# Ranking marks in a fused kernel: rows counted from an expert's end formed on VectorE, products of marks in the rounded format

## The chip, the cores and the metric

The kernel runs on one core of a Trainium2 chip. Its time is the device time of one execution in microseconds (us), the median of several runs. The engines are TensorE (PE in the profile, its weight loads PEld), VectorE (DVE), ScalarE (ACT), GpSimd (POOL) and SyncE (SP, which issues most of the transfers).

## What is computed

Four images (B = 4) of 512 rows are embedded by `einsum('bhid,oi,od->bho')` into rows of 256 numbers; 32 text rows are appended to each, which makes 544 rows. Layer norm, gated linear attention with 16 heads, and an output product follow, added to the rows. Then comes a second layer norm and a mixture of eight experts, of which each row takes the best two:

```
logits = jnp.clip(xf @ Wr, -CLAMP, CLAMP)
top_v, top_i = jax.lax.top_k(logits, K)
oh = experts[:, None] == jnp.arange(E)[None, :]
pos = jnp.sum(jnp.cumsum(oh.astype(jnp.int32), axis=0) * oh, axis=-1) - 1
kept = pos < cap
xe = jnp.zeros((E, cap + 1, D), x.dtype).at[experts, pos_safe].set(xf[tokens])[:, :cap]
h = jax.nn.silu(jnp.einsum('ecd,edf->ecf', xe, W1)) * jnp.einsum('ecd,edf->ecf', xe, W3)
ye = jnp.einsum('ecf,efd->ecd', h, W2)
out = jnp.zeros((T, D), x.dtype).at[tokens].add(wk[:, None] * yp)
```

The place of a row in its expert (`pos`) is a running count over all rows before it. Here it is called the rank, and this is what the change is about. E = 8 experts, a capacity of 680 rows each, D = 256, F = 1024.

## The kernel before

**Stages.** The attention part works tile by tile: each image has four tiles of 128 rows and one of 32. The steps of the four images overlap. The order of the steps on each engine is written out by hand in five lists (`PE_ORDER`, `ACT_ORDER` and so on); a name such as `rank.4@7` is step rank of round 4 with its result in PSUM cell 7. Steps wait for each other by semaphores, one for each engine and kind of step (`need(...)`). Behind the attention part stand the experts in a loop, with the weights split into two rounded parts and three products for each pair (`three`, line 1951 of the profile). Seven of the eight blocks of expert 0's first half are computed ahead, while the last rows are still being sorted (steps early_turn, early_up, early_split).

**Rounds.** The 20 tiles are ranked in six rounds: `ROUNDS = [(0, 5), (5, 10), (10, 13), (13, 15), (15, 18), (18, 20)]`. A round of n tiles has these steps:

- top2 (DVE, L1795 to L1804): marks in `taken`, 1.0 where a row takes an expert, n groups of 8 columns.
- limits (DVE, L1831 to L1847): the last allowed place for each mark, and the running count `cum`.
- rank (PE, L2224 to L2228): one product of `strict` (ones above the diagonal) with the marks, n - 1 products of `ones` with the marks, and one product of `ones` with `cum`, so n + 1 in all.
- weigh (DVE, L1870 to L1878): the two gate values.
- slots (DVE, L1890 to L1905): from the rank to the row of the table `xe_rows` that each row is written to.
- row_scatter (POOL, L1099): the write itself, two indirect transfers for a tile.

**Late rounds.** Image 3's last rows must not take the places that the early expert work reads. So in rounds 4 and 5 (`LATE`) a row beyond the first part is placed counting from the expert's end. For this PE forms a second rank, mirrored: another n + 1 products, with marks scaled by -2 (`late_taken`, L1831) and a count made from `late_base` (`late_cum`, L1845 and L1847). In the profile both live in sb_raw. Rank of round 4 or 5 waits for its own limits step besides top2.

**The order around the late rounds.** On PE: attn_out.3.3, rank.4, xn2_turn.3.3, xn2_turn.3.4, router.3.3, router.3.4, early_turn.1, early_turn.2, counts, early_turn.0, rank.5, early_up.0. On DVE: top2.4, limits.4, ln2_newton.3.1, weigh.4, slots.4, router.3.3, router.3.4, top2.5, limits.5, shift.5, early_turn.1, weigh.5, early_turn.2, early_turn.0, slots.5, counts. SP issues the three loads for the early turns once all rows of images 0 to 2 are written. xn2_turn (L2200) waits for ScalarE's ln2_apply (L1377), which waits for ln2_newton (L1506 to L1510).

**Constants.** GpSimd makes `ones`, `blocks`, `upper` and `strict` at the start (L944 to L955). PE begins with eight warming transposes (L2018), then multiplies `ones` with the token weights (L2022).

## Time and profile before

| | |
|---|---|
| median of 3 runs | 591.35 us |
| the runs | 590.81, 591.35, 595.16 us |
| span of the profiled execution, which is all that is known of its time | 591.0 us |
| PE busy | 566.8 us (96%), 4846 instructions |
| DVE busy | 377.3 us (64%) |
| ACT busy | 335.4 us (57%) |
| POOL busy | 343.1 us (58%) |
| mean granted TensorE clock | 0.973 of full |

Busy time is the time in which an engine works on at least one instruction. A timeline line has start, duration, engine, line of the kernel, operation, result <- operands, shape and count; several like instructions in a row are merged, and a bracket at the end tells how long the engine was idle before and who released it. PE's instructions are pipelined: their durations overlap, so the cost of a group is read from the start of one group to the start of the next. A product of plain 32-bit numbers stands in the trace as two records, one in the rounded format (F32R) as one. The attention part lasts until about 264 us, the experts from there to the end.

### The profile page before, as it was taken

How to read it: one execution, taken by the hardware profiler on the slowest of the kernel's cores; microseconds unless marked ns; L12 is line 12 of the kernel's file. 1: busy time of each engine (PE TensorE's matmuls, PEld its weight loads, DVE VectorE, ACT ScalarE, POOL GpSimd, SP SyncE). 2: the span in 40 equal slices, each digit the busy share in tenths (PEclk: the TensorE clock that was granted, in tenths of full speed). 3: DMA queues.
4: the chain of work that ended last, by engine and by line, in shares of the span. 5: the costliest groups of instructions: out<-in, count | busy, mean ns of one | idle time of the engine just before them, and what ended most of it. 6: DMA issues, size and time to landing. Idle time of an engine off the chain costs nothing.

```text
span 591.0 us, 13921 instructions
## 1 busy us (share of the span) xinstructions
PE 566.8 (96%) x4846; PEld 528.9 (89%) x4846; DVE 377.3 (64%) x1008; ACT 335.4 (57%) x892; POOL 343.1 (58%) x399
## 2 busy tenths in 40 slices
PE   8989999999899999779999999999999999999995
PEld 6988888888788867578999999999999999999995
DVE  4657866878667977765636739458377385583551
ACT  3788786557768865324627537356265374562540
POOL 8334414311867874552396759676776686777415
PEclk9999999999999999659999999999999999999999
DMA  7992402200302111224463650823715608323104
GB/s 269 250 298 78 153 10 67 102 20 19 130 28 73 61 49 39 76 85 138 153 149 87 192 115 12 260 31 83 206 15 188 115 6 264 33 65 78 19 2 48
DMA packets 44587, 60.09 MB, mean 102 GB/s; under 512 B 4529, under 2 KB 33137, under 8 KB 44530
## 3 DMA queue, kind: packets, MB, share of 16 engines
q1 hardware_dynamic: 36850, 49.50, 27.0%
q0 software_dynamic: 7680, 9.86, 9.9%
q8 instruction: 31, 0.51, 0.4%
q14 instruction: 26, 0.21, 0.1%
HBM read 41.30 MB, written 18.05 MB: 100 GB/s over the span
## 4 chain that ended last, share of the span: by engine, by line
PE 91%; DVE 5%; issue 2%; ACT 1%; POOL 0%; ACTq 0%; POOLq 0%; DVEq 0%
PE ps L1951 48%; PE ps L1998 15%; PE ps L2192 3%; PE ps L2178 3%; PE ps L2137 3%; PE ps L1993 3%; PE ps L2173 2%; PE ps L2086 2%; PE ps L2185 1%; PE ps L2207 1%; PE ps L1972 1%; PE ps L2153 1%; PE ps L2226 1%; PE ps L2200 1%; PE ps L2103 1%
## 5 line engine op out<-in xcount | busy, mean ns | idle before, releaser
L1951 PE MATMUL ps<-sb_xe_hi,sb_rounded 128*128 128x256 f32 (+1 forms) x1024 | 206.0, 296 | 0.0
L1951 PEld LDWEIGHTS ps<-sb_xe_hi,sb_rounded 128*128 128x128 f32 x1024 | 165.9, 190 | 0.0
L1951 PE MATMUL ps<-sb_xe_lo,sb_rounded 128*128 128x320 f32 (+1 forms) x512 | 151.4, 296 | 0.0
L1951 PEld LDWEIGHTS ps<-sb_xe_lo,sb_rounded 128*128 128x128 f32 x512 | 97.1, 190 | 0.0
L1998 PE MATMUL ps<-sb_rounded,sb_h_hi 128*128 128x256 f32 x512 | 94.2, 285 | 0.0
L1461 DVE TENSOR_TENSOR sb_dec<-ps,sb_gate 128x256 f32<-128x256 f32 (+1 forms) x121 | 55.2, 456 | 54.5 <-ACT sb_gate L1165 51.4
L1165 ACT ACTIVATE sb_gate<-ps 128x256 f32<-128x256 f32 (+1 forms) x121 | 49.2, 407 | 66.2 <-PE ps L1951 65.4
L999 POOL DMA_INDIRECT out_rows<-sb_att,sb_s_token x40 | 61.8, 1545 | 29.1 <-DVE sb_att L1472 22.6
L1998 PEld LDWEIGHTS ps<-sb_rounded,sb_h_hi 128*128 128x128 f32 x512 | 78.3, 188 | 0.0
L1491 DVE TENSOR_TENSOR sb_h_lo<-sb_dec,sb_h_hi 128x256 fp32r<-128x256 f32 x128 | 69.6, 544 | 4.2 <-ACT sb_h_hi L1426 3.8
L1998 PE MATMUL ps<-sb_rounded,sb_h_lo 128*128 128x256 f32 x256 | 71.9, 281 | 0.0
L1020 POOL TENSOR_TENSOR sb_rounded<-sb_x_in,sb_rounded 128x256 fp32r<-128x256 f32 x64 | 50.3, 835 | 28.4 <-ACT sb_rounded L1132 28.4
L1020 POOL TENSOR_TENSOR sb_rounded<-sb_raw,sb_rounded 128x256 fp32r<-128x256 f32 x64 | 49.8, 799 | 23.2 <-ACT sb_rounded L1132 23.0
L1472 DVE TENSOR_SCALAR sb_att<-ps,sb_s_gate 128x256 f32<-128x256 f32 x40 | 19.4, 484 | 67.2 <-PE ps L1998 65.3
L1099 POOL DMA_INDIRECT xe_rows<-sb_xr,sb_slot_of x40 | 39.2, 981 | 28.4 <-issue 18.0
L1156 ACT ACTIVATE sb_xe_hi<-ps 128x256 fp32r<-128x256 f32 (+1 forms) x37 | 13.3, 361 | 72.9 <-PE ps L1972 72.9
L1173 ACT ACTIVATE sb_h_hi<-sb_dec 128x256 fp32r<-128x256 f32 (+1 forms) x121 | 52.8, 437 | 0.9
L723 POOL TENSOR_TENSOR sb_rounded<-sb_x_in,sb_rounded 128x512 fp32r<-128x512 f32 x18 | 24.2, 1344 | 42.0 <-ACT sb_rounded L1205 42.0
L1998 PEld LDWEIGHTS ps<-sb_rounded,sb_h_lo 128*128 128x128 f32 x256 | 48.1, 188 | 0.0
L1951 PE MATMUL ps<-sb_xn_hi,sb_rounded 128*128 128x272 f32 x192 | 42.6, 299 | 1.9 <-DVE sb_gk L1706 1.9
L1951 PE MATMUL ps<-sb_rounded 128*128 128x256 f32 x336 | 43.4, 285 | 0.7 <-issue 0.7
L1951 PEld LDWEIGHTS ps<-sb_rounded 128*128 128x128 f32 x336 | 41.2, 191 | 1.1 <-issue 1.0
(226 smaller groups left out, 1143.3 us busy)
## 6 DMA issues: line engine op xcount, KB each, us to landing
sb_raw<-in_L_ffn_W SPq DMA_DIRECT2D x16, 512.0 KB, 5.9
sb_x_in<-in_L_ffn_W SPq DMA_DIRECT2D x16, 512.0 KB, 4.4
sb_x_in<-in_x SPq DMA_DIRECT2D x14, 512.0 KB, 3.9
xe_rows<-sb_xr SPq DMA_DIRECT2D x3, 1457.5 KB, 13.3
sb_att<-xe_rows SPq DMA_DIRECT2D x32, 132.5 KB, 2.2
sb_xn<-in_L_ffn_W SPq DMA_DIRECT2D x8, 512.0 KB, 4.2
sb_h<-in_L_ffn_W SPq DMA_DIRECT2D x8, 512.0 KB, 4.9
out_rows<-sb_h SPq DMA_DIRECT2D x16, 128.0 KB, 1.7
```

What stands on the lines that cost most here:

```text
L723: return eng.tensor_tensor(xt_lo[:, n % 2, four, :], x_in[:, n % 2, 4 * q * P:4 * (q + 1) * P].rearrange("p (k t) -> p k t", k=4), xt_hi[: ...
L999: pool.indirect_dma_start(out_rows, bass.IndirectOffsetOnAxis(ap=s_token[0:r, n:n + 1], axis=0), ye[0:r, n, :], None, compute_op=ALU.add). ...
L1020: ins = pool.tensor_tensor(w13[:, f, w, 1, :, :], raw[:, w, :, cols], w13[:, f, w, 0, :, :].bitcast(F32), ALU.subtract)
L1099: pool.indirect_dma_start(xe_rows, bass.IndirectOffsetOnAxis(ap=slot_of[0:CH[c], k, g:g + 1], axis=0), xr[0:CH[c], b % 2, c, :], None).the ...
L1165: made(act.activation(gate_flat[:, ex.scratch(f, half)], ps[2 * ex.lane(f, half)][:, 0:width], ACT.Silu), "act", s)
L1173: made(act.activation(h_hi[half][:, f, lift:lift + width], dec_flat[:, ex.scratch(f, half)], ACT.Copy), "act", s)
L1461: made(dve.tensor_tensor(dec_flat[:, cols], ps[2 * ex.lane(f, half) + 1][:, 0:width], gate_flat[:, cols], ALU.mult), "dve", s)
L1472: made(dve.tensor_scalar(ye[0:r, n, :], ps[BANK[s]][0:r, 0:D], s_gate[0:r, n:n + 1], None, ALU.mult), "dve", s)
L1491: ins = dve.tensor_tensor(low[:, f, a0:a1], dec_flat[:, at + a0:at + a1], h_hi[half][:, f, lift + a0:lift + a1].bitcast(F32), ALU.subtract)
L1951: ins = pe.matmul(out_ap, lhs, rhs, start=(first and i == 0), stop=(last and i == n - 1))
L1993: ins = pe.matmul(ps[BANK[s]][:, 0:D], h_hi[0][:, f, 0:2 * r], w2s[:, f, ww, :], start=(f == 0 and ww == 0), stop=(f == FT - 1 and ww == 1))
L1998: ins = pe.matmul(ps[BANK[s]][0:r, 0:D], hh[:, f, ho:ho + r], w2s[:, f, ww, :], start=(f == 0 and i == 0), stop=(f == FT - 1 and i == 2))
```

## The change

- The second set of products in rounds 4 and 5 is gone, and with it `late_taken` and `late_cum`. In round 4 PE forms once the product of `ones` with `late_base` (8 columns, L2221 of the new kernel). In slots.4 DVE copies it to SBUF (L1886), and in both rounds it forms the mirrored rank in PSUM from the rank by one operation, -2 times the rank plus that total (L1888).
- `taken`, `strict` and `ones` are held in the rounded format F32R (0 and 1 are exact in it), and the products of marks use it. The product with `cum`, whose numbers are larger, stays in plain 32-bit. It now comes first in the round.
- Rank no longer waits for the limits step of its own round.
- limits loses the scaled marks (L1831) in rounds 4 and 5 and `late_cum` (L1847) in rounds 3 and 4.
- At the start GpSimd fills `upper` with 1.0 and copies it to `ones` with a conversion.

The diff, cut to its core:

```
-        strict = sb("strict", [P, P])
-        ones = sb("ones", [P, P])
+        strict_exact = sb("strict", [P, P], F32R)
+        ones_exact = sb("ones", [P, P], F32R)
+        ones = ones_exact[:, :].bitcast(F32)
...
-        taken = sb("taken", [P, TM * E])
+        taken = sb("taken", [P, TM * E], F32R)
...
-            link(pool.memset(ones[:, :], 1.0))
+            link(pool.memset(upper[:, :], 1.0))
+            link(pool.tensor_copy(ones_exact[:, :], upper[:, :]))
...
-                    if r in LATE or r + 1 in LATE:
+                    if r in LATE or r + 1 == LATE[0]:
...
-                    if r in LATE:
-                        dve.tensor_scalar(late_taken[:, 0:n * E], taken[:, 0:n * E], -2.0, None,
-                                          ALU.mult).then_inc(chain["dve"], 1)
-                        link.n += 1
...
-                    if r + 1 in LATE:
+                    if r + 1 == LATE[0]:
                         link(ins)
-                        if r + 1 == LATE[0]:
-                            link(dve.scalar_tensor_tensor(late_base, row_end[:, 1, :], 1.0 / P, cum[:, r + 1, :],
-                                                          ALU.mult, ALU.add))
-                        ins = dve.scalar_tensor_tensor(late_cum[r + 1], cum[:, r + 1, :], -2.0, late_base, ALU.mult, ALU.add)
+                        ins = dve.scalar_tensor_tensor(late_base, row_end[:, 1, :], 1.0 / P, cum[:, r + 1, :],
+                                                       ALU.mult, ALU.add)
...
                     if at[0] in LATE:
+                        if at[0] == LATE[0]:
+                            link(dve.tensor_copy(late_total, half_bank(("rank", at[0]))[:, 2 * n * E:(2 * n + 1) * E]))
+                        mirrored = half_bank(("rank", at[0]))[:, n * E:2 * n * E].rearrange("p (c e) -> p c e", e=E)
+                        link(dve.scalar_tensor_tensor(mirrored, rank.rearrange("p (c e) -> p c e", e=E), -2.0,
+                                                      late_total.rearrange("p (a e) -> p a e", a=1).to_broadcast([P, n, E]),
+                                                      ALU.mult, ALU.add))
...
-                    ways = [(taken, cum[:, r, :])]
-                    if r in LATE:
-                        need("dve", "limits", r)
-                        ways.append((late_taken, late_cum[r]))
-                    for k, (marks, earlier) in enumerate(ways):
...
+                    if r == LATE[0]:
+                        pe.matmul(bank[:, 2 * n * E:(2 * n + 1) * E], ones[:, :], late_base, start=True, stop=True)
+                    to = bank[:, 0:n * E]
+                    pe.matmul(to.rearrange("p (c e) -> p c e", e=E), ones[:, :],
+                              cum[:, r, :].rearrange("p (a e) -> p a e", a=1).to_broadcast([P, n, E]),
+                              start=True, stop=False, skip_group_check=True)
+                    for m in range(1, n):
+                        pe.matmul(to[:, m * E:n * E], ones_exact[:, :], taken[:, 0:(n - m) * E], start=False, stop=False,
+                                  skip_group_check=True)
+                    ins = pe.matmul(to, strict_exact[:, :], taken[:, 0:n * E], start=False, stop=True, skip_group_check=True)
```

On TensorE, round 4 is now five products instead of eight. Before, with the transposes of image 3's last tiles behind it:

```order
L2224 MATMUL ps<-sb_taken,sb_strict 128x24 [waits dve_limits,dve_top2,dve_attn_out]
L2226 MATMUL ps<-sb_taken,sb_ones 128x16
L2226 MATMUL ps<-sb_taken,sb_ones 128x8
L2228 MATMUL ps<-sb_cum,sb_ones 128x24
L2224 MATMUL ps<-sb_raw,sb_strict 128x24
L2226 MATMUL ps<-sb_raw,sb_ones 128x16
L2226 MATMUL ps<-sb_raw,sb_ones 128x8
L2228 MATMUL ps<-sb_raw,sb_ones 128x24
L2200 MATMUL ps<-sb_ident,sb_xr 128x128 [waits dve_router,act_ln2_apply]
```

The same place in the changed kernel:

```order
L2221 MATMUL ps<-sb_raw,sb_ones 128x8 [waits dve_limits,dve_top2,dve_attn_out]
L2223 MATMUL ps<-sb_cum,sb_ones 128x24
L2227 MATMUL ps<-sb_taken,sb_ones 128x16
L2227 MATMUL ps<-sb_taken,sb_ones 128x8
L2229 MATMUL ps<-sb_taken,sb_strict 128x24
L2202 MATMUL ps<-sb_ident,sb_xr 128x128 [waits dve_router,act_ln2_apply]
```

The wait named dve_limits now means the limits step of round 3, not of round 4. Round 5 goes from six products to three in the same way.

On VectorE, the end of top2.4, then limits.4 and the start of ln2_newton.3.1 (L1506), before:

```order
L1804 SCALAR_TENSOR_TENSOR sb_taken<-sb_raw,sb_valid 128x24 [waits dve_chain]
L1831 TENSOR_SCALAR sb_raw<-sb_taken 128x24 [waits dve_top2]
L1835 TENSOR_TENSOR sb_raw<-sb_taken,sb_row_end 128x48
L1840 TENSOR_REDUCE sb_found<-sb_taken 128x8
L1841 TENSOR_TENSOR sb_cum<-sb_cum,sb_found 128x8 [waits dve_chain]
L1847 SCALAR_TENSOR_TENSOR sb_raw<-sb_cum,sb_raw 128x8 [waits dve_chain]
L1506 TENSOR_TENSOR sb_y<-sb_y 128x2 [waits act_ln2_apply,pool_ln2_apply,act_ln2_rsqrt]
```

And in the changed kernel, where two operations are gone from this place:

```order
L1806 SCALAR_TENSOR_TENSOR sb_taken<-sb_raw,sb_valid 128x24 [waits dve_chain]
L1833 TENSOR_TENSOR sb_raw<-sb_taken,sb_row_end 128x48 [waits dve_top2]
L1838 TENSOR_REDUCE sb_found<-sb_taken 128x8
L1839 TENSOR_TENSOR sb_cum<-sb_cum,sb_found 128x8 [waits dve_chain]
L1508 TENSOR_TENSOR sb_y<-sb_y 128x2 [waits act_ln2_apply,pool_ln2_apply,act_ln2_rsqrt]
```

## Rows read from the trace of the kernel before

**Rows 1.** The page: the span, TensorE's busy time, the chain that ended last by engine

```profile
span 591.0 us, 13921 instructions
...
PE 566.8 (96%) x4846; PEld 528.9 (89%) x4846; DVE 377.3 (64%) x1008; ACT 335.4 (57%) x892; POOL 343.1 (58%) x399
...
PE 91%; DVE 5%; issue 2%; ACT 1%; POOL 0%; ACTq 0%; POOLq 0%; DVEq 0%
```

**Rows 2.** Busy time by stretch: engines in order, granted clock, DMA share, GB/s

```profile
200.00:230.00 30.00, 28.42 (x337) 21.35 (x335) 23.64 (x70) 21.03 (x50) 21.08 (x31) 0.94 0.13 41
...
222.00:224.00 2.00, 2.00 (x26) 1.34 (x27) 1.85 (x7) 0.54 (x3) 0.00 (x0) 0.50 0.07 19
...
242.00:244.00 2.00, 2.00 (x8) 1.45 (x9) 0.87 (x5) 0.34 (x1) 1.70 (x2) 0.50 0.37 136
...
268.00:270.00 2.00, 2.00 (x14) 2.00 (x13) 0.88 (x3) 0.91 (x2) 1.55 (x2) 0.90 0.12 34
```

**Rows 3.** Timeline of PE, rounds 0 and 2 and their followers: start, duration, operation

```profile
143.45 0.37 PE L2224 MATMUL ps<-sb_taken,sb_strict 128*128 128x40 f32 x2
...
144.76 1.44 PE L1951 MATMUL ps<-sb_rounded 128*128 128x256 f32 x10
...
229.86 0.40 PE L2224 MATMUL ps<-sb_taken,sb_strict 128*128 128x24 f32 x2
...
230.77 0.68 PE L2185 MATMUL ps<-sb_sq,sb_blocks 128*128 128x256 f32 x2
```

**Rows 4.** Timeline of PE, rounds 3, 4 and 5 and their followers

```profile
241.71 0.45 PE L2224 MATMUL ps<-sb_taken,sb_strict 128*128 128x16 f32 x2
...
242.95 1.92 PE L2192 MATMUL ps<-sb_wo,sb_og 128*32 128x256 f32 x4
...
252.74 0.59 PE L2224 MATMUL ps<-sb_taken,sb_strict 128*128 128x24 f32 x2 [4.16 <-DVE sb_raw L1847]
...
256.14 1.01 PE L2200 MATMUL ps<-sb_ident,sb_xr 128*128 128x128 f32 x4
...
261.95 0.61 PE L2224 MATMUL ps<-sb_taken,sb_strict 128*128 128x16 f32 x2
...
264.53 0.61 PE L1951 MATMUL ps<-sb_xe_hi,sb_rounded 128*128 128x320 f32 x1
```

**Rows 5.** Weight loads of plain operands (tile view), rounded ones (page: busy us, mean ns)

```profile
L2226 PEld LDWEIGHTS ps<-sb_taken,sb_ones x28: 191/192/333, 143.6 to 262.5; 128*128 128x128 f32 x28
...
L1951 PEld LDWEIGHTS ps<-sb_xe_hi,sb_rounded 128*128 128x128 f32 x1024 | 165.9, 190 | 0.0
```

**Rows 6.** Timeline of DVE in rounds 4 and 5

```profile
251.54 0.18 DVE L1804 SCALAR_TENSOR_TENSOR sb_taken<-sb_raw,sb_valid 128x24 f32<-128x24 f32 x1
...
252.43 0.17 DVE L1847 SCALAR_TENSOR_TENSOR sb_raw<-sb_cum,sb_raw 128x8 f32<-128x8 f32 x1
...
253.32 0.16 DVE L1510 SCALAR_TENSOR_TENSOR sb_nmr<-sb_mv,sb_rstd 128x2 f32<-128x2 f32 x1
...
261.43 0.42 DVE L1911 TENSOR_TENSOR sb_xe_lo<-ps,sb_xe_hi 128x256 fp32r<-128x256 f32 x1
...
262.73 0.61 DVE L1911 TENSOR_TENSOR sb_xe_lo<-ps,sb_xe_hi 128x256 fp32r<-128x256 f32 x2
```

**Rows 7.** Timeline of ACT: last normalisations and the first early turn

```profile
253.52 1.09 ACT L1377 ACTIVATE sb_xr<-sb_h,sb_nmr,sb_rstd 128x256 f32<-128x256 f32 x2 [3.13 <-DVE sb_nmr L1510]
...
259.99 0.38 ACT L1406 ACTIVATE sb_xe_hi<-ps 128x256 fp32r<-128x256 f32 x1 [2.57 <-PE ps L2240]
```

**Rows 8.** Timeline of PE between rounds 4 and 5

```profile
259.26 1.11 PE L2240 MATMUL ps<-sb_ident,sb_raw 128*128 128x128 f32 x4 [0.58 <-DMA sb_raw<-xe_rows]
...
261.37 0.25 PE L2234 MATMUL ps<-sb_cum,sb_ones 128*1 128x8 f32 x4 [0.99 <-DVE sb_cum L1841]
```

**Rows 9.** Timeline at the start: constants on POOL, first product with ones

```profile
3.09 0.13 POOL L950 MEMSET sb_mv<- 128x40 f32 x1
...
3.65 3.78 PE L2022 MATMUL ps<-sb_att,sb_ones 1*128 1x256 f32 x8
```

More of the change, by code:

```diff
@@ L570, in fusion_kernel @@
         late = raw13[:, 1024:2048]
-        late_below, late_taken = late[:, 0:2 * TM * E], late[:, 2 * TM * E:3 * TM * E]
-        late_cum = {r: late[:, 512 + E * i:512 + E * (i + 1)] for i, r in enumerate(LATE)}
+        taken_read = taken[:, :].bitcast(F32)
+        late_below, late_total = late[:, 0:2 * TM * E], late[:, 512:512 + E]
         late_base = late[:, 768:768 + E]
@@ L954, in _ @@
                                pattern=[[1, P]], channel_multiplier=-1).then_inc(consts, 1)
-            pool.affine_select(out=strict[:, :], in_=ones[:, :], compare_op=ALU.is_gt, fill=0.0, base=0,
+            pool.affine_select(out=strict_exact[:, :], in_=ones[:, :], compare_op=ALU.is_gt, fill=0.0, base=0,
                                pattern=[[1, P]], channel_multiplier=-1).then_inc(consts, 1)
@@ L1827, in _ @@
                             need("pool", "w13_split", f)
-                    mine = taken[:, 0:n * E].rearrange("p (a c e) -> p a c e", a=1, e=E)
+                    mine = taken_read[:, 0:n * E].rearrange("p (a c e) -> p a c e", a=1, e=E)
                     ways = 2 if r in LATE else 1
-                    if r in LATE:
-                        dve.tensor_scalar(late_taken[:, 0:n * E], taken[:, 0:n * E], -2.0, None,
-                                          ALU.mult).then_inc(chain["dve"], 1)
-                        link.n += 1
                     limit = late_below if r in LATE else below
@@ L1873, in _ @@
                     exps, total = shifted[:, 0:n, :], gates[:, 1, 0:n]
-                    link(dve.tensor_tensor(exps, exps, taken[:, 0:n * E].rearrange("p (c e) -> p c e", e=E), ALU.mult))
+                    link(dve.tensor_tensor(exps, exps, taken_read[:, 0:n * E].rearrange("p (c e) -> p c e", e=E), ALU.mult))
                     link(dve.tensor_reduce(total, exps, AX.X, ALU.add))
@@ L2217, in _ @@
                         need.once(consts, CONSTS)
-                    ways = [(taken, cum[:, r, :])]
-                    if r in LATE:
-                        need("dve", "limits", r)
-                        ways.append((late_taken, late_cum[r]))
-                    for k, (marks, earlier) in enumerate(ways):
-                        to = bank[:, k * n * E:(k + 1) * n * E]
-                        pe.matmul(to, strict[:, :], marks[:, 0:n * E], start=True, stop=False, skip_group_check=True)
-                        for m in range(1, n):
-                            pe.matmul(to[:, m * E:n * E], ones[:, :], marks[:, 0:(n - m) * E], start=False, stop=False,
-                                      skip_group_check=True)
-                        ins = pe.matmul(to.rearrange("p (c e) -> p c e", e=E), ones[:, :],
-                                        earlier.rearrange("p (a e) -> p a e", a=1).to_broadcast([P, n, E]),
-                                        start=False, stop=True, skip_group_check=True)
+                    if r == LATE[0]:
[8 more added lines that the diff above has]
+                    ins = pe.matmul(to, strict_exact[:, :], taken[:, 0:n * E], start=False, stop=True, skip_group_check=True)
                 elif kind == "counts":
```

2 lines of the change are left out of this document (1 added, 1 removed).

## The prediction

> **What bounds the kernel now.** I read four views. First the page: TensorE is busy for 566.8 of 591.0 us, and the chain that ended last runs 91% over TensorE [rows 1]. So the first question is how much TensorE time the change takes out, and the second whether that time becomes idle time. Then the stretches: late in the attention part the granted clock is at half, 1.2 instead of 2.4 GHz. It is so in 222 to 224 us, and again in 242 to 244 us, and it comes back only in 268 to 270 us (0.90 over those two) [rows 2]. A product before 268 us therefore costs double. Then TensorE's timeline around the rounds [rows 3, 4, 8], and last DVE and ACT in rounds 4 and 5, because there TensorE waits: 4.16 us for the limits step of round 4 [rows 4], 0.58 us for a transfer and 0.99 us for the running count [rows 8].
>
> **What one product costs.** At full clock round 0 has six products between 143.45 and 144.76 us, 0.218 each; round 2 has four in 0.91 us, 0.228 each [rows 3]. At half clock round 3 has three in 1.24 us, round 4 eight in 3.40, round 5 six in 2.58: 0.41 to 0.43 each [rows 4]. They have 8 to 40 columns and cost the same, so it is the weight load of 128 columns that is paid. A plain product is two records in the trace, a rounded one is one. The load of one record takes 191 to 192 ns with plain operands at full clock and 190 ns on average with rounded ones [rows 5]. I conclude that a rounded product of few columns costs one record: half a plain one, 0.11 us at full and 0.21 us at half clock. No row shows a rounded product of few columns. The bounds are 0 (nothing but what hides) and the plain product's own 0.22 or 0.43 us; I take the middle because the load durations speak for it.
>
> The Trainium skill, page "TensorE: Matmul & The Clock Gate", section "Weight-path perf modes — Fast Weight Load (FWL) and DoubleRow", says that 128 weights that are not FP32 are loaded in a fast mode, measured at about twice the speed. If F32R counted as not FP32, a rounded product would cost half as much again, and some 0.7 us more would be saved at full clock and as much at half. The two equal load durations speak against it: the wide rounded products do not show such a faster load.
>
> **The change part by part, on TensorE.**
> - Rounds 0 and 1: five products of marks each, 5 x 0.11 = 0.55 us each. Round 2: three, 0.33 us. Together 1.4 us at full clock.
> - Round 3: two products, 2 x 0.21 = 0.42 us.
> - Round 4: eight plain products (3.40 us) become two plain and three rounded: 2 x 0.425 + 3 x 0.21 = 1.5 us.
> - Round 5: six (2.58 us) become one plain and two rounded: 0.85 us.
>
> That is 1.4 + 0.4 + 1.9 + 1.7 = 5.4 us of TensorE time. It is not the gain; the late part has other limits.
>
> **Rounds 0 to 2.** Between 200 and 230 us TensorE is busy for 28.42 of 30 us [rows 2]. Most of the 1.4 us should pass on, but some stretches in between end in waits for DVE, which has its own work there. Bounds 0 and 1.4; I take 0.9, as the chain is 91% TensorE [rows 1] but in the last 30 us less than that.
>
> **The late stretch, step by step.** First without the 0.42 us of round 3.
> 1. Rank 4 waits for the marks alone (and for limits 3, long done). Marks are written at 251.54 + 0.18 = 251.72 us [rows 6]; with the 0.14 us from DVE's last write (252.43 + 0.17) to TensorE's start at 252.74 [rows 4, 6] it starts at 251.86, 0.9 us earlier, and ends at about 253.35.
> 2. The next step, xn2_turn.3.3, needs ACT's normalisation, which starts at 253.52 [rows 7], right after DVE's Newton steps end at 253.48 [rows 6]. Limits 4 loses two small operations, together 0.3 us (one shows 0.17 and each chained one some 0.2 [rows 6]). ACT starts at 253.2, its first half of 1.09 us ends at 253.8, and TensorE starts at 253.9 instead of 256.14 [rows 4]: 2.2 us earlier. TensorE idles for 0.5 us ahead of it.
> 3. Routers, top2.5 and limits.5 follow 2.2 us earlier, and limits.5 is 0.1 shorter. So the count would be ready for TensorE at 259.0 instead of 261.37 [rows 8].
> 4. But the early turns stand ahead of the counts, and they wait for a transfer until 259.26 [rows 8]. It hangs on the scatters of images 0 to 2 and does not hang on rank 4. **Here the gain is cut.** Turns, counts and early_turn.0 run until 260.7, rank 5 until 261.6.
> 5. early_up.0, the first dense step, needs DVE's low parts of all three early turns. ACT ends the first at 259.99 + 0.38 = 260.37 [rows 7]; DVE, no longer behind, takes it at 260.4 instead of 261.43, and with the same 1.91 us from there to the end of the last (262.73 + 0.61) [rows 6] it is done at 262.3. TensorE starts early_up.0 at 262.45 instead of 264.53 [rows 4]: 2.1 us earlier.
> 6. Round 3's 0.42 us lies ahead of the output product at 242.95 [rows 4], of the routers behind it and so of slots.3 and the scatters that the transfer waits for. It moves all of this: 2.5 us in all.
>
> Slots.4 gains two operations and slots.5 one, some 0.2 us each by the small operations [rows 6]. Slots.4 is covered: its rank is ready 3 us earlier and the next thing on DVE waits for the routers. If that cover were gone it costs 0.4 us. Slots.5 delays the last scatters and the choice of the cut, but these move 2.5 us earlier with the rest. On GpSimd one conversion of 128x128 is added ahead of all constants, about 0.3 us. The first constants that TensorE waits for are done by 3.09 + 0.13 = 3.22 us, and TensorE starts on `ones` at 3.65 [rows 9]; 0.3 us fit in the gap. Bounds 0 and 0.3 us; I take 0.
>
> **The clock.** After 264.53 TensorE runs dense and gets its full clock back at about 268.1 us. If it comes back at the same delay after early_up.0, nothing is added. If it comes back at the same instant, 2.5 us more are at half clock, which gives 1.25 us back. If half of the slow stretch is spared, the gain is 1 to 2 us larger. I take 0, and keep -1.3 and +1.8 for the range.
>
> **Sum.** 0.9 + 2.5 = 3.4 us. 591.0 - 3.4 = 587.6 us against the profiled execution's span, the only time that is known of it. The median of the runs is 0.35 above that, so I predict **588.0 us**. 1% is 5.9 us, about what a measurement tells from no change.
>
> **Rivals.**
> - *Forecast, 58%.* Its own range is 586.3 to 589.8: late part 1.2 to 3.8, early rounds 0.4 to 1.4.
> - *Idle time, 14%.* The saved time turns into waits: rounds 0 to 2 give nothing since DVE sets the pace there, and early_up.0 starts only 1 us earlier, as the early loads or DVE's turns hold it. For it: the three waits named above all end on others. Against it: steps 1 to 5 run over DVE and ACT work that moves too. 591.35 - 1.0 = 590.3 us.
> - *The rounded product costs as much as the plain one, 8%.* Then the format does nothing. Rank 5 takes 3 x 0.43 = 1.3 us and ends at 262.0, still ahead of 262.3, so the late 2.1 us stay: 589.2 us.
> - *The clock is spared, 9%.* TensorE was idle for 4.16 us ahead of rank 4 and less afterwards. With everything earlier, the fall at 242 us may come later or the return sooner. The two output products and routers from 242.95 to 248.6 at full clock give 2.8 us, the start of early_up another 1.8: 588.0 - 4.6 = 583.4 us.
> - *Slower: the clock stays down longer, 11%.* The removed products leave TensorE with idle time exactly where it is at half clock: 0.5 us ahead of xn2_turn.3.3, some 2.5 us ahead of the early turns, 0.8 us ahead of early_up.0. If full clock comes back later than now, or drops once more as in 222 to 224 us, each us of TensorE work at half clock costs 0.5 us. It decides from 6.8 us of additional slow work, where the gain of 3.4 us is gone. With 10 us: 588.0 + 5.0 = 593.0 us. Over 1% slower would need some 19 us. The Trainium skill, page "TensorE: Matmul & The Clock Gate", section "Part 1: The HAM clock gate (the "warmup" mystery)", says that half clock is the default and activity lifts it; by that rule a thinner stretch is likelier to stay slow, which is this rival. The trace agrees in so far as the return at 268 us comes inside the first dense stretch [rows 2, 4].
>
> The range of 585.0 to 592.0 us takes in the forecast, the idle time, the format and a part of both clock cases. Faster by over 1% (under 585.4): 10%, nearly all from the spared clock. Slower by over 1%: 3%. Within 1%: 87%.
>
> **What would show it.** Rank 0 in about 0.8 us; rank 4 starting less than 0.2 us after the marks, and taking 1.5 us; idle time ahead of the early turns with a transfer as its releaser; early_up.0 some 3 us earlier counted from the start, 2.5 counted from round 3. Wrong would be: weight loads of rounded marks that cost double; the early loads landing earlier than TensorE asks, which would make the gain larger; a longer or additional stretch at half clock, to be read first.

## The result

The changed kernel takes 590.56 us, the median of 22 runs (588.57 to 595.11). The kernel before, on the same chips, takes 594.73 us (22 runs, 590.34 to 598.51; one more far out at 902.28 is among them). The ratio is **0.9947, with an interval of 0.9931 to 0.9963**: 3.1 us faster (2.2 to 4.1), and no difference by the bound of 1%. The ratio is not that of the two medians, which differ by 4.2 us; the means, without the one far out, differ by 3.3. The forecast was 588.0 us and 3.35 us faster than the median then known. So the change was sized well and the time was 2.6 us too low. The kernel before had shown three runs and a profile from the low half of its own spread.

One execution of each kernel cannot show a gain of 3 us in its span, because executions of one kernel differ by more. So 199 executions of this study were put together, by kernel, each with its span and its mean granted clock. Within a kernel, the span grows by 0.65 us (error 0.03) for each us of clock lost (span times one minus the mean clock; two us at half clock are one us lost), and 0.9 us of scatter remain. Below, "at equal clock" means a difference after this correction. It has two limits. If a change itself shortens the time at half clock, the correction takes that part of its gain away. And the kernel before alone differs at equal clock by up to 0.9 us between the three chips used, so less than 1 us between kernels from different chips is not told from nothing.

### The profile page after: what moved, and what is told of

The parts are those of the page before. It is cut to its first block, busy times and chain, and to the rows that moved or that the text cites. A ratio compares the mean times of both kernels' runs of the same rounds, so it can differ in the third digit from the quotient of the medians.

```text
span 589.3 us, 13856 instructions
## 1 busy us (share of the span) xinstructions
PE 562.3 (95%) x4814; PEld 524.6 (89%) x4814; DVE 380.8 (65%) x1007; ACT 335.2 (57%) x892; POOL 344.0 (58%) x400
## 4 chain that ended last, share of the span: by engine, by line
PE 86%; DVE 6%; issue 2%; POOL 2%; ACT 2%; DMA 1%; SPq 0%; ACTq 0%; DVEq 0%; POOLq 0%
PE ps L1953 47%; PE ps L2000 15%; PE ps L2194 3%; PE ps L2180 3%; PE ps L2139 3%; PE ps L1995 3%; PE ps L2175 2%; PE ps L2088 1%; PE ps L1974 1%; PE ps L2209 1%; PE ps L2155 1%; PE ps L2187 1%; POOL xe_rows L1101 1%; DVE sb_gk L1601 1%; PE ps L2202 1%
## 5 line engine op out<-in xcount | busy, mean ns | idle before, releaser
L1493 DVE TENSOR_TENSOR sb_h_lo<-sb_dec,sb_h_hi 128x256 fp32r<-128x256 f32 x128 | 71.4, 558 | 4.2 <-ACT sb_h_hi L1428 3.8
L1953 PE MATMUL ps<-sb_xn_hi,sb_rounded 128*128 128x272 f32 x192 | 44.0, 307 | 1.8 <-DVE sb_gk L1708 1.8
```

Source lines behind the costliest of these rows:

```text
L1493: ins = dve.tensor_tensor(low[:, f, a0:a1], dec_flat[:, at + a0:at + a1], h_hi[half][:, f, lift + a0:lift + a1].bitcast(F32), ALU.subtract)
L1953: ins = pe.matmul(out_ap, lhs, rhs, start=(first and i == 0), stop=(last and i == n - 1))
```

## The profile after

The page of the changed kernel: span, busy times, chain by engine.

```profile
span 589.3 us, 13856 instructions
...
PE 562.3 (95%) x4814; PEld 524.6 (89%) x4814; DVE 380.8 (65%) x1007; ACT 335.2 (57%) x892; POOL 344.0 (58%) x400
...
PE 86%; DVE 6%; issue 2%; POOL 2%; ACT 2%; DMA 1%; SPq 0%; ACTq 0%; DVEq 0%; POOLq 0%
```

Against [rows 1], TensorE is busy for 4.5 us less, and the span is 1.7 us shorter. Read round by round, the six rounds take some 5.4 us less, as forecast; the busy time of the span also holds what the clock did elsewhere. The chain runs less over TensorE and more over POOL, ACT and a transfer.

TensorE in round 0 of the changed kernel (start, duration, operation):

```profile
144.55 0.37 PE L2223 MATMUL ps<-sb_cum,sb_ones 128*128 128x40 f32 x2
144.75 0.59 PE L2227 MATMUL ps<-sb_taken,sb_ones 128*128 128x32 f32 x4
145.19 0.27 PE L2229 MATMUL ps<-sb_taken,sb_strict 128*128 128x40 f32 x1
145.31 1.45 PE L1953 MATMUL ps<-sb_rounded 128*128 128x256 f32 x10
```

Four rounded products start at 144.75 and the next at 145.19: 0.11 us each, half of the plain 0.218 [rows 3]. The round takes 0.76 us instead of 1.31. The weight loads of the rounded products with `ones` (shortest, median and longest in ns) take what the plain ones took, at half their number, 14 instead of 28 [rows 5]:

```profile
L2227 PEld LDWEIGHTS ps<-sb_taken,sb_ones x14: 191/192/333, 144.7 to 262.0; 128*128 128x128 f32 x14
```

TensorE in the late rounds. Brackets give the idle time before, and its releaser:

```profile
243.43 0.45 PE L2223 MATMUL ps<-sb_cum,sb_ones 128*128 128x16 f32 x2
...
253.10 0.56 PE L2221 MATMUL ps<-sb_raw,sb_ones 128*128 128x8 f32 x2 [3.25 <-issue]
...
253.94 0.57 PE L2227 MATMUL ps<-sb_taken,sb_ones 128*128 128x16 f32 x2
254.37 0.37 PE L2229 MATMUL ps<-sb_taken,sb_strict 128*128 128x24 f32 x1
255.23 1.01 PE L2202 MATMUL ps<-sb_ident,sb_xr 128*128 128x128 f32 x4 [0.50 <-issue]
...
259.98 1.11 PE L2239 MATMUL ps<-sb_ident,sb_raw 128*128 128x128 f32 x4 [2.22 <-DMA sb_raw<-xe_rows]
...
261.61 0.61 PE L2223 MATMUL ps<-sb_cum,sb_ones 128*128 128x16 f32 x2
...
263.15 0.61 PE L1953 MATMUL ps<-sb_xe_hi,sb_rounded 128*128 128x320 f32 x1 [0.52 <-issue]
```

Round 3 starts 1.7 us later than before, counted from the start of the span. That is the front of the program in this execution: the clock drops once more there (see below), and TensorE waits 0.93 us for VectorE at 233.19 us, ahead of an output product, where no other trace has such a wait. So the late part is counted from round 3's start, 243.43 here and 241.71 before [rows 4, 8]:

| us after round 3's start | before | after | gain | forecast |
|---|---|---|---|---|
| rank 4 | 11.03 | 9.67 | 1.36 | 1.3 |
| xn2_turn.3.3 | 14.43 | 11.80 | 2.63 | 2.6 |
| early_turn.1 | 17.55 | 16.55 | 1.00 | 0.4 |
| early_up.0 | 22.82 | 19.72 | 3.10 | 2.5 |

A second profile of the changed kernel (c_after, below) has 19.62 in the last line. In both kernels the clock was at half from round 3's start on.

VectorE at the three places where TensorE waits for it, same kernel:

```profile
252.82 0.18 DVE L1806 SCALAR_TENSOR_TENSOR sb_taken<-sb_raw,sb_valid 128x24 fp32r<-128x24 f32 x1
...
260.10 0.17 DVE L1839 TENSOR_TENSOR sb_cum<-sb_cum,sb_found 128x8 f32<-128x8 f32 x1
261.12 0.42 DVE L1913 TENSOR_TENSOR sb_xe_lo<-ps,sb_xe_hi 128x256 fp32r<-128x256 f32 x1 [0.56 <-ACT sb_xe_hi L1408]
...
262.44 0.61 DVE L1913 TENSOR_TENSOR sb_xe_lo<-ps,sb_xe_hi 128x256 fp32r<-128x256 f32 x2
```

Rank 4 starts 0.10 us after the marks are written (253.00). The running count is ready at 260.27, and TensorE asks for it at 261.03, so the wait of 0.99 us [rows 8] is gone. VectorE now stands idle until ACT has the first early turn, and needs 1.93 us from there to the end of the last (1.91 before [rows 6]).

The extra 0.6 us at early_turn.1 comes from the transfer. The last scatter of image 2 (POOL) and the three loads that SP issues, before:

```profile
253.03 0.86 POOL L1099 DMA_INDIRECT xe_rows<-sb_xr,sb_slot_of  x1 [0.31 <-issue]
...
255.69 1.58 SPq L917 DMA_DIRECT2D sb_raw<-xe_rows  x3
```

and after:

```profile
254.31 0.86 POOL L1101 DMA_INDIRECT xe_rows<-sb_xr,sb_slot_of  x1 [0.30 <-issue]
...
256.55 1.58 SPq L918 DMA_DIRECT2D sb_raw<-xe_rows  x3
```

From round 3's start to the end of that scatter it is 12.18 us before and 11.74 after: 0.44 earlier, round 3's own saving. From there to the loads it is 1.80 and 1.38 us, from the loads to TensorE 3.57 and 3.43. These last 0.56 us are the extra gain. The larger part of it goes with the mirrored rank, not with the format: from the scatter's end to the loads it is 1.80, 1.90 and 1.72 us in the three kernels that form both sets on TensorE (before, and e1 and e7 below), and 1.37 to 1.39 in the other eleven. Why the scatter is seen as landed sooner there, no run shows.

**The clock.** Stretches of the changed kernel (length; busy time of PE, PEld, DVE, ACT, POOL; granted clock, DMA share, GB/s):

```profile
44.00:46.00 2.00, 1.92 (x10) 1.92 (x11) 1.94 (x8) 1.98 (x5) 1.10 (x2) 0.62 0.35 126
...
208.00:210.00 2.00, 1.55 (x5) 1.18 (x4) 1.53 (x6) 1.50 (x6) 1.08 (x2) 0.58 0.06 12
...
222.00:224.00 2.00, 2.00 (x27) 1.55 (x25) 1.39 (x6) 1.39 (x4) 0.19 (x1) 1.00 0.72 239
...
242.00:244.00 2.00, 1.94 (x12) 1.97 (x12) 1.76 (x14) 1.11 (x3) 1.47 (x2) 0.62 0.32 117
...
266.00:268.00 2.00, 2.00 (x14) 2.00 (x14) 0.49 (x1) 0.81 (x2) 1.60 (x2) 0.91 0.30 93
```

The late stretch at half clock lasts from 242.5 to 266.4 us, 23.9 us instead of 27.3 (241.1 to 268.4). This is not the change's doing alone, as e6 and g1, which are made from the changed kernel, have 27.3 us again. The drop at 222 to 224 [rows 2] is gone, and there are new ones at 44 and at 208 us. The sum is 30.7 us in both profiles. c_after has drops at 208 and at 221 and none at 44. So the earlier drops belong to the execution, and they move everything behind them.

## The experiments

Times are medians. Ratios are against the kernel before on the same chips. The last column is one trace each, and it holds luck of the clock: in the traces of e2 and g2 round 3 still ran at full clock, which alone makes the number smaller.

| kernel | runs | us | ratio, interval | at equal clock, us | round 3 to early_up.0 |
|---|---|---|---|---|---|
| before | 69 | 593.9 to 594.8 | 1 | 0 | 22.82 |
| the change | 22 | 590.56 | 0.9947 (0.9931 to 0.9963) | -2.5 ± 0.2 | 19.72 |
| c_after | 12 | 591.57 | 0.9960 (0.9932 to 0.9988) | -2.4 ± 0.3 | 19.62 |
| e1_format_only | 12 | 593.49 | 0.9982 (0.9956 to 1.0007) | -1.1 ± 0.3 | 20.81 |
| e2_mirror_only | 12 | 590.27 | 0.9954 (0.9930 to 0.9977) | -2.2 ± 0.3 | 18.99 |
| e3_own_limits | 12 | 591.07 | 0.9957 (0.9930 to 0.9983) | -3.1 ± 0.3 | 19.75 |
| e6_turns_first | 8 | 590.20 | 0.9915 (0.9884 to 0.9946) | -3.5 ± 0.3 | 19.02 |
| g1_round1_plain | 12 | 590.88 | 0.9939 (0.9916 to 0.9962) | -2.7 ± 0.3 | 19.73 |
| e7_dose_early | 6 | 602.12 | 1.0122 (1.0090 to 1.0155) | +5.9 ± 0.4 | 22.83 |
| e5_fill_rank4 | 7 | 590.86 | 0.9932 (0.9902 to 0.9961) | | |
| e4_fill | 6 | 589.23 | 0.9907 (0.9872 to 0.9942) | | 19.66 |
| g2_og_dve | 8 | 590.80 | 0.9939 (0.9908 to 0.9970) | -3.3 ± 0.3 | 18.72 |
| g3_og_turns | 7 | 590.70 | 0.9922 (0.9893 to 0.9951) | -4.0 ± 0.4 | 18.91 |
| g4_og_turns_fill | 6 | 586.55 | 0.9858 (0.9830 to 0.9885) | | 18.86 |

Kernels with filling products have no value at equal clock, as the clock is what they change. c_after is the changed kernel once more, for its spread.

> The changed kernel once more, beside the others on the same chip, as the base for those made from it: ratio 0.9931 to 0.9963 as in its first comparison, and the stretches at half clock at other places than in its first profile, except the one from about rank 3 to the early work, which both theories expect each time.

**e1_format_only: the rounded format alone.** Both sets of products stay, both in the format (`taken` holds both sets of marks), and so do the wait for the round's own limits and the small operations of limits.

Against the kernel before:

```
-        late_below, late_taken = late[:, 0:2 * TM * E], late[:, 2 * TM * E:3 * TM * E]
+        taken_read = taken[:, :].bitcast(F32)
+        late_below, late_taken = late[:, 0:2 * TM * E], taken[:, 3 * E:6 * E]
...
-                        pe.matmul(to, strict[:, :], marks[:, 0:n * E], start=True, stop=False, skip_group_check=True)
+                        pe.matmul(to, strict_exact[:, :], marks[:, 0:n * E], start=True, stop=False, skip_group_check=True)
```

> The kernel before with the format alone: taken, strict and ones in the rounded format, the two sets of products and all waits as before. Theory (the late gain comes from the removed set and from DVE, the early gain from the format): the stretch from rank 0's first record to the first record behind it falls from 1.31 to 0.77 us; round 4 from 3.40 to 2 x 0.425 + 6 x 0.21 = 2.1 us, round 5 from 2.58 to 1.7 us. early_up.0 starts only about 0.9 us earlier than before, counted from rank 3. Total 0.9 early and 0.9 + 0.4 late, some 2 us, ratio 0.9965. Rival (the format is all of it): ratio 0.9947, the changed kernel's.

TensorE of e1:

```profile
254.33 0.36 PE L2227 MATMUL ps<-sb_taken,sb_strict 128*128 128x24 f32 x1 [4.17 <-DVE sb_raw L1850]
...
261.05 1.11 PE L2243 MATMUL ps<-sb_ident,sb_raw 128*128 128x128 f32 x4 [2.06 <-DMA sb_raw<-xe_rows]
...
264.40 0.61 PE L1954 MATMUL ps<-sb_xe_hi,sb_rounded 128*128 128x320 f32 x1
```

The old wait of 4.17 us ahead of rank 4 is back, and still 2.0 of the 3.1 late us are there in this trace, where 0.9 was expected. Up to early_turn.1 it gains only 0.1. Then rank 5 is 1.72 us long instead of 2.58, and the count's wait of 0.99 us is gone. Over its runs the whole gives only 1.1 us, at equal clock and by the ratio, which includes 1. Why the runs show less than the one trace stays open.

**e2_mirror_only: the mirrored rank from VectorE, all products plain.**

```
-        taken = sb("taken", [P, TM * E], F32R)
+        taken = sb("taken", [P, TM * E])
```

and the same for `strict` and `ones`.

> The changed kernel with all products plain: the mirrored rank by DVE, no wait for the own limits step. Theory: rank 0 takes 1.31 us as before; round 4 five products at 0.425 = 2.1 us, which ends before ACT's normalisation plus lag by 0 to 0.1 us, so that xn2_turn.3.3 starts nearly as in the changed kernel; round 5 takes 1.3 us and ends with DVE's early turns. early_up.0 starts 2.1 to 2.7 us earlier than before counted from rank 3. Total about 2.3 us, ratio 0.996. Rival (the format is all of it): ratio 1.000.

It has nearly the whole gain: 0.9954 beside 0.9947. After minus e2 is -0.3 us (error 0.3) at equal clock. Its early_up.0 comes 18.99 us after round 3, even sooner than in the changed kernel, because the clock fell later in this execution: it was at full during round 3, whose products cost half, and in the output product behind it. That stretch of e2, columns as above:

```profile
242.00:244.00 2.00, 2.00 (x17) 1.76 (x18) 1.80 (x13) 0.88 (x3) 1.66 (x2) 1.00 0.37 136
```

From rank 4 to early_up.0 it is 10.02 us, as in the changed kernel (10.05). So what the format adds on top of the mirrored rank is not told from nothing.

**e3_own_limits: rank waits for its own limits again.**

```
-                    if r:
+                    if r in LATE:
+                        need("dve", "limits", r)
+                    elif r:
                         need("dve", "limits", r - 1)
```

> The changed kernel, but rank waits in rounds 4 and 5 for the limits step of its own round again. Theory: rank 4 starts 0.4 to 0.6 us later, its end is still at about the start of xn2_turn.3.3, which waits for ACT and moves by 0.1 us or less; ahead of rank 5 the limits step is long done. The same time as the changed kernel within 0.2 us. Rival (the wait of 4.16 us was what held the kernel): 0.5 us longer.

TensorE of e3 at rank 4 and at the step behind it:

```profile
252.93 0.56 PE L2223 MATMUL ps<-sb_raw,sb_ones 128*128 128x8 f32 x2 [3.83 <-DVE sb_cum L1839]
...
254.41 1.04 PE L2202 MATMUL ps<-sb_ident,sb_xr 128*128 128x128 f32 x4
```

Rank 4 waits 3.83 us instead of 3.25. The 0.50 us of idle time ahead of xn2_turn.3.3 is gone, and xn2_turn.3.3 comes 11.73 us after round 3 (11.80 without the wait). So with the round down to five products the wait that the change takes away is worth nothing: ACT's normalisation holds the next step anyway. At equal clock e3 is 0.6 us ahead of the change, with an error of 0.3. The half microsecond that the rival expected it to lose is not there.

**e6_turns_first: VectorE takes the three early turns before weigh.5.**

```
-shift.5 early_turn.1 weigh.5 early_turn.2 early_turn.0 slots.5
+shift.5 early_turn.1 early_turn.2 early_turn.0 weigh.5 slots.5
```

> The changed kernel with one step moved on DVE: weigh.5 behind early_turn.2 and early_turn.0 instead of ahead of them. Theory (step 5: early_up.0 is held by DVE's early turns, and these by weigh.5): DVE ends the turns at about ACT's end of the last plus 0.3 us, TensorE starts early_up.0 right behind rank 5, 0.5 us earlier than in the changed kernel; total 0.5 us less, which the interval hardly shows. Rival (something else releases early_up.0): no earlier start.

TensorE of e6, the end of rank 5 and early_up.0:

```profile
261.60 0.61 PE L2223 MATMUL ps<-sb_cum,sb_ones 128*128 128x16 f32 x2
...
262.26 0.36 PE L2229 MATMUL ps<-sb_taken,sb_strict 128*128 128x16 f32 x1
262.48 0.61 PE L1953 MATMUL ps<-sb_xe_hi,sb_rounded 128*128 128x320 f32 x1
```

The idle 0.52 us ahead of early_up.0 is gone. From rank 5's start it comes after 0.88 us instead of 1.54. It shows step 5: VectorE's turns set early_up.0 in the changed kernel. What it is worth is less clear. At the expert loop this trace is no earlier, 35.50 us after round 3 beside 35.03 and 35.46 in the two profiles of the change, as the clock stayed at half until 268.2 us. Over its runs e6 is 1.0 us (error 0.4) ahead of the change at equal clock.

**e7_dose_early: the kernel before, with the products of marks of rounds 0 to 2 formed two more times**, into columns that nobody reads. That is 26 plain products more at full clock, 5.7 us.

```
+                        for _ in range(2 if r < 3 else 0):
+                            pe.matmul(bank[:, 128:128 + n * E], strict[:, :], marks[:, 0:n * E], start=True, stop=True)
```

and the products of `ones` in the same way.

> The kernel before with each product of marks of rounds 0, 1 and 2 formed three times (the two additional results are read by nobody): 26 more plain products at 0.218, 5.7 us of TensorE time. Theory (most of the time of these rounds passes on, 0.9 of 1.4 us in the forecast): 3.7 to 5.7 us longer, ratio 1.006 to 1.010. Rival (it is hidden, DVE sets the pace there): under 1 us, ratio below 1.002.

It is 1.2% slower, 5.9 us at equal clock. By the ratio it is 7.3 us, more than the theory's 5.7; its mean clock is lower too (0.966 beside 0.972), which no expectation had. So time that is **added** here passes on in full by the corrected total. Its one trace does not show this place by place: of 2.2 us added in round 0 only 0.9 are seen at rank 1 (37.99 us from rank 0, 37.09 before). And it doesn't say that time taken out passes on:

**g1_round1_plain: the changed kernel, with round 1 in plain format.**

```
+                    plain = r == 1
+                    o, s, tk = [t[:, :].bitcast(F32) if plain else t for t in (ones_exact, strict_exact, taken)]
```

> The changed kernel with the products of marks of round 1 plain again (1.26 us instead of 0.76). Where rank 1 is rounded, all seven traces have a wait of TensorE of 0.45 us for POOL's sb_og at about 208 us, right behind one of 0.97 us, and half clock at 208 to 214 us; where rank 1 is plain, none of three has either. Theory (the 0.5 us that round 1 saves ends in that wait and brings the clock down there): the wait is gone, full clock at 208 to 214 us, from rank 1 to rank 2 about 1 us less than the 49.5 us of the changed kernel, and the total 0.5 to 1 us less. Rival (chance in when the clock falls): the half clock stays there, and the total is 0.5 us more.

TensorE at rank 1 and at the output product behind it. Before:

```profile
180.54 0.31 PE L2224 MATMUL ps<-sb_taken,sb_strict 128*128 128x40 f32 x2
...
207.54 0.41 PE L2185 MATMUL ps<-sb_sq,sb_blocks 128*128 128x64 f32 x2 [1.01 <-DVE sb_gk L1706]
207.94 1.10 PE L2192 MATMUL ps<-sb_wo,sb_og 128*128 128x256 f32 x4
```

After, rounded:

```profile
181.12 0.31 PE L2223 MATMUL ps<-sb_cum,sb_ones 128*128 128x40 f32 x2
...
208.50 2.05 PE L2194 MATMUL ps<-sb_wo,sb_og 128*128 128x256 f32 x4 [0.45 <-POOL sb_og L1077]
```

g1, plain in this round only:

```profile
181.64 0.31 PE L2223 MATMUL ps<-sb_cum,sb_ones 128*128 128x40 f32 x2
...
209.03 1.10 PE L2194 MATMUL ps<-sb_wo,sb_og 128*128 128x256 f32 x4
```

From rank 1 to this product it is 27.40, 27.38 and 27.39 us. The 0.5 us that round 1 saves become a wait of 0.45 us for GpSimd. The wait is absent in before, e2 and g1, and it stands in every kernel whose round 1 is rounded. I had also thought that this wait brings the clock down at 208 us. That falls: g1 lacks the wait and has the drop all the same, at 210 to 214 us, and its time is that of the change.

**Filling the idle time, e4_fill and e5_fill_rank4.** Products of constants, 512 columns each, whose results nobody reads, stand ahead of steps that wait:

```
+FILL = {('router', 3, 0): 6, ('rank', 4): 13, ('xn2_turn', 3, 3): 5, ('early_turn', 1): 10, ('early_up', 0): 3}
...
+                for _ in range(FILL.get(step, 0)):
+                    pe.matmul(ps[3].rearrange("p (a t) -> p a t", a=4), ones_exact[:, :],
+                              strict_exact[:, :].rearrange("p (a t) -> p a t", a=1).to_broadcast([P, 4, P]),
+                              start=True, stop=True)
```

e5 has only the 13 ahead of rank 4.

> The changed kernel with additional products of two constant tiles (512 columns, rounded, result in PSUM bank 3 that nobody reads) while TensorE waits: 6 ahead of router.3.0, 13 ahead of rank 4, 5 ahead of xn2_turn.3.3, 10 ahead of early_turn.1, 3 ahead of early_up.0. Theory (the late stretch is at half clock because TensorE idles there, and this costs 2.8 us for the output products and routers and 1.8 us in the early work): the granted clock stays full from rank 3 on, early_up.0 starts about 3 us earlier, the stretch behind it saves 1.5 us: 4 to 5 us less than the changed kernel, ratio to the kernel before 0.986 to 0.988. Rival (the clock falls whatever TensorE does, or the filling is itself in the way): half clock as before, each filling product costs 0.43 us and 5 to 8 us are added, ratio 1.003 to 1.008.

> As the kernel with all fillings, but only the 13 ahead of rank 4. The clock has fallen by then (at about rank 3), so at half clock they take 5.5 us against a wait of 3.3 us: rank 4 starts 2 us later. Theory: full clock comes back while they run or at their end, so that all behind it, early_up.0's start included, runs at full clock; the two about cancel, ratio 0.990 to 0.997. Rival (only work ahead of the fall helps): half clock until 268 us, 2 us longer than the changed kernel.

TensorE of e4 at attn_out.3.3 and the early turns:

```profile
246.67 2.04 PE L2199 MATMUL ps<-sb_wo,sb_og 128*128 128x256 f32 x4 [1.19 <-POOL sb_og L1078]
...
259.74 0.66 PE L2244 MATMUL ps<-sb_ident,sb_raw 128*128 128x128 f32 x4 [1.38 <-DMA sb_raw<-xe_rows]
...
262.66 0.39 PE L1954 MATMUL ps<-sb_xe_hi,sb_rounded 128*128 128x320 f32 x1
...
276.51 0.63 PE L1975 MATMUL ps<-sb_ident,sb_att 128*128 128x128 f32 x4 [1.38 <-DVE sb_dec L1930]
```

The last line is the first step of the expert loop. In the changed kernel it is

```profile
278.46 0.63 PE L1974 MATMUL ps<-sb_ident,sb_att 128*128 128x128 f32 x4 [1.38 <-DVE sb_dec L1929]
```

Two stretches of e4, columns as above:

```profile
246.00:250.00 4.00, 3.33 (x9) 2.73 (x10) 2.40 (x12) 0.22 (x1) 3.23 (x4) 0.57 0.28 103
250.00:264.00 14.00, 11.92 (x70) 9.04 (x69) 10.83 (x61) 4.39 (x11) 8.11 (x10) 1.00 0.32 101
```

The clock is at full from 250 to 264 us, where the changed kernel has half, and over its six runs the mean granted clock is 0.988 instead of 0.973. Yet early_up.0 is not earlier (19.66 us after round 3), because the transfer still lands when it does, and a new wait of 1.19 us for POOL's `og` stands ahead of attn_out.3.3. The gain of 1.5 us against the changed kernel in the span (587.7 to 589.2, means) matches the first expert stretch at full clock: from early_up.0 to the expert loop it takes 13.85 us instead of 15.31. It is short of the 4 to 5 us that the theory had. e5 fills one of five places, and the clock falls again at 257.8 us; no gain.

**g2, g3, g4: the next holders taken away.** g2 forms `og` of tile 3.3 on VectorE, to free POOL's queue for the scatters. g3 is g2 with e6's order. g4 is g3 with filling products at four places.

```
-top2.3 weigh.3 og.3.4 limits.3 router.3.0 mix.3.3 attn_out.3.4
+top2.3 weigh.3 og.3.4 limits.3 router.3.0 mix.3.3 og.3.3 attn_out.3.4
...
-w2_split.6 og.3.1 w2_split.7 scores.3.3 state.3.3 ln2_apply.3.0 row_scatter.10 row_scatter.12 og.3.3 row_scatter.11
+w2_split.6 og.3.1 w2_split.7 scores.3.3 state.3.3 ln2_apply.3.0 row_scatter.10 row_scatter.12 row_scatter.11
```

and in g4 alone

```
+FILL = {('router', 3, 0): 6, ('rank', 4): 12, ('xn2_turn', 3, 3): 4, ('early_turn', 1): 11}
```

> The changed kernel with og.3.3 (0.74 us on POOL, in the midst of the row scatters) moved to DVE behind mix.3.3. Theory (the early turns are held by the transfer, the transfer by the last scatters of image 2, and these by POOL's queue): the scatters of round 3 end 0.3 to 0.7 us earlier, the early loads land as much earlier, and early_up.0 starts 0.3 to 0.7 us earlier counted from rank 3. Rival (POOL has slack, slots.3 releases the last scatters): nothing moves.

> Both moves: og.3.3 on DVE and the early turns ahead of weigh.5. Theory: 0.6 us from the turns and up to 0.5 us from the transfer, early_up.0 at 18.3 to 19.0 us from rank 3 against 19.7 in the changed kernel; ratio 0.990 to 0.994. Rival: only the turns count, 19.0 us.

> The kernel with both moves and fillings that fit the waits at full clock (products of constant tiles, 512 columns, read by nobody): 6 ahead of router.3.0, 12 ahead of rank 4, 4 ahead of xn2_turn.3.3, 11 ahead of early_turn.1. In the kernel with the first fillings TensorE waited 1.19 us for POOL's og.3.3 ahead of attn_out.3.3, and the clock fell there. Theory: that wait is gone, the clock stays full from rank 3 through the early work, attn_out.3.3 follows at once, early_up.0 starts 18 us after rank 3 and the first expert's turns 13.9 us later: 3 us less than the kernel with both moves and no fillings, ratio 0.985 to 0.988. Rival (POOL's chain of scatters holds the transfer, so a faster TensorE only waits longer): 1.7 us less, from the early work alone.

POOL ahead of the last four scatters of image 2, in g3:

```profile
250.73 0.95 POOL L1101 DMA_INDIRECT xe_rows<-sb_xr,sb_slot_of  x1 [2.68 <-DVE sb_slot_of L1907]
```

g2 and g3 change little, 0.8 and 1.5 us against the change at equal clock, and their intervals overlap with the change's. The theory of g2 is wrong and its rival right: with `og` gone POOL stands idle for 2.68 us until VectorE's slots of round 3 are there (1.64 in the changed kernel), so slots.3 releases the last scatters, and not POOL's queue. (In g4, where the clock is full here, the scatters follow each other without such a gap.) The 18.72 us of g2 are the clock, as round 3 ran at full; from rank 4 to early_up.0 it is 10.14 us (10.05 in the change). What g3 gains at early_up.0 it has from the order of e6. **g4 is the best of the study: 586.55 us, ratio 0.9858**, faster than both kernels. Its page:

```profile
span 585.4 us, 13921 instructions
...
PE 566.5 (97%) x4847; PEld 526.8 (90%) x4847; DVE 376.9 (64%) x1008; ACT 334.6 (57%) x892; POOL 341.8 (58%) x399
```

Three stretches of it, columns as above:

```profile
248.00:250.00 2.00, 0.54 (x5) 0.57 (x6) 1.82 (x8) 0.00 (x0) 1.39 (x3) 1.00 0.28 102
...
252.00:258.00 6.00, 5.89 (x20) 4.89 (x21) 3.91 (x22) 0.58 (x2) 2.51 (x3) 0.50 0.39 109
260.00:270.00 10.00, 9.99 (x68) 9.93 (x69) 7.21 (x33) 5.10 (x11) 5.58 (x6) 1.00 0.22 75
```

TensorE is busy for 4.2 us more than in the changed kernel and the span is 3.9 us shorter. The early expert work runs at full clock from its start. One late drop remains, at 252 to 259 us. It was not forecast, and ahead of it TensorE was busy for only 0.54 of 2 us, in a wait of 1.50 us for rank 4 that the filling left open. During it TensorE works on filling products (5.89 of 6 us busy), so most of it costs nothing. early_up.0 comes 18.86 us after round 3, no earlier than in g3 (18.91), where 18 was expected: what the filling gives lies behind it. From round 3 to the expert loop it is 32.73 us instead of 35.03. These 2.3 us are a part only: the mean spans differ by 4.4 us, and in this profile 1.7 of the 3.9 us lie ahead of round 3, where the kernels hardly differ. Where the rest comes from no run shows.

## Why the prediction was right or wrong

- **The base: the step that failed, and the largest miss.** "The median of the runs is 0.35 above that, so I predict 588.0 us" set the time on three runs. In 22 runs the kernel before has 594.73 us, 3.4 above the 591.35 that were shown. The profiled execution was taken at its span, 591.0; the changed kernel's profiled execution takes 591.04 us for a span of 589.3, so 1.7 us lie around a span, and before's execution was one of about 592.7 us. Set on 594.73, the same sum gives 591.3 us, beside 590.56 measured.
- **Cost of a rounded product: right.** Half the plain one at both levels of the clock. At full clock 0.11 us; at half clock rank 4's two rounded products of `ones`, in the changed kernel, take 0.43 us together (253.94 to 254.37). The rival with equal costs is out. The Trainium skill, page "TensorE: Matmul & The Clock Gate", section "Weight-path perf modes — Fast Weight Load (FWL) and DoubleRow", has weights that are not FP32 loaded about twice as fast. By that rule a rounded product here would cost some 0.055 us, an estimate. The trace does not agree for F32R: 0.11 us each, and a median load of 192 ns.
- **Rounds 0 to 2: the term of 0.9 us was too large.** Round 0's 0.55 us does pass on: from rank 0 to rank 1 it is 37.09 us before and 36.57 and 36.32 in two profiles after. Round 1's 0.5 us ends in the wait for POOL's `og`, by g1 in full. From rank 1 to rank 2 the profiles of before and after, with equal time at half clock, even have 0.2 us more (49.32 and 49.54). From rank 0 to rank 2 that makes 86.41 and 86.11, a gain of 0.3 us. Round 2's 0.33 us seems to pass on: where the clock was still full, from rank 2 to rank 3 it is 11.55 us with plain products (e2) and 11.22 to 11.35 with rounded ones (c_after, e3, g2). So the traces give 0.6 us and the runs 0.3: after minus e2 is -0.3 ± 0.3 at equal clock, and that also holds what the format gives late. How much too large 0.9 was stays open between these. What misled is "the chain is 91% TensorE": the share of the whole span said nothing of this place, where TensorE already waits 1.01 us for VectorE just ahead of the product, and GpSimd is the next to hold it.
- **Steps 1 to 3: right, within 0.1 us.** And e3 shows what they said: step 1 alone is worth nothing, as ACT holds the next step.
- **Step 4: right in its mechanism, off in size.** The transfer cuts the gain, with 2.22 us of idle time ahead of the early turns. It landed 1.0 us earlier than before, not 0.42. The steps from the last scatter to the turns took 0.56 us less, which the prediction had at nothing. This is the term that made the late part 3.1 instead of 2.5 us.
- **Step 5: right.** From early_turn.1 to early_up.0 it is 5.27 us before and 3.17 after, 2.1 earlier as forecast, with 0.52 us of idle time (0.8 forecast; from early_turn.1 to rank 5 it took 1.63 us, and the prediction had 1.4). e6 shows that VectorE holds it.
- **Start-up: right.** TensorE starts on `ones` at 3.64 us instead of 3.65.
- **The clock: 0 was nearly right.** In the profiled pair the time at half clock is 30.7 us in both (full clock came back at 268.4 us before, by [rows 2], and not at 268.1). Over all executions the mean clock is 0.9732 after and 0.9716 before. That is 1.0 us of clock lost less, worth 0.7 us at 0.65 each, and it is why the gain is smaller at equal clock. Whether the change makes this is not shown. Neither the rival with a longer slow time nor the one with a spared clock came. e4 shows that a spared clock is worth 1.5 to 1.8 us at the start of early_up, where the rival priced 1.8: 13.85 us from early_up.0 to the expert loop, 15.31 after and 15.61 before. The Trainium skill, page "TensorE: Matmul & The Clock Gate", section "Part 1: The HAM clock gate (the "warmup" mystery)", has the clock follow TensorE's activity. The filling agrees: 0.988 instead of 0.973. The change, with TensorE busy for 4.5 us less, did not lower it.
- **"early_up.0 some 3 us earlier from the start": wrong** in this profile, 1.4. The front of the program made the difference, with one more drop of the clock and the wait of 0.93 us for VectorE.
- **Two parts that don't add up.** The prediction priced format and mirror as one sum. In the traces each alone gives most of the late gain: 2.0 of 3.1 us by the format, and nearly all by the mirror (at equal clock 1.1 and 2.2 of 2.5 us for the whole kernel). Both shorten rank 5, which stands ahead of the same next holder, VectorE's turns.

The balance: late part 3.1 us and front 0.3 to 0.6, in all 3.4 to 3.7 in the traces. In the runs it is 3.1 (2.2 to 4.1), and 2.5 at equal clock. That the gain came out so near the 3.4 of the sum is in part luck: one term was too large and one too small.

## What to carry to other kernels

Before a sum is set on a median, ask how many runs it has and where the profiled execution stands among them; here that mattered more than any term. Count a change from the next fixed point ahead of it, not from the start of the span, when earlier stretches drop to half clock at will. And after the busy time that is saved ask for each place who holds the next product: a saving of 0.5 us became a wait of 0.45 us for GpSimd, and one of 2.6 us was cut to 1.0 by a transfer. The change with two steps moved and the idle time filled with products nobody reads is 1.4% faster than the kernel before, where the change alone gives 0.5%.

## What was not expected of the hardware

- Executions of one kernel on one core spread over some 7 us (589.0 to 595.8 us of span for the kernel before, 69 runs). Time at half clock goes with it: 0.65 us of span for each us of clock lost (error 0.03).
- Drops to half clock come at places that change from one execution to the next (44, 208, 221 us). At 222 us before, TensorE was busy throughout the drop [rows 2], and for 1.56 of the 2 us from 218 to 220, ahead of it. Ahead of the one at 44 us in the changed kernel it was busy for 0.24 of 2 us. What starts them stays open. The wait of 0.45 us at 208 us is not needed for it, by g1.
- 33 and 37 more products on TensorE, the busiest engine, did not make the kernel slower (g4, e4): the time fell with the higher clock.
